# Attention steps of a transformer layer: both score products in one block of row tiles, with exp and maximum split by PSUM bank

## The chip, the cores and the metric

The kernel runs on one core of a Trainium2 chip. A core has TensorE (PE in the profile, its weight loads apart as PEld), VectorE (DVE), ScalarE (ACT), GpSimd (POOL) and SyncE (SP), which meet through semaphores. The metric is the device time in microseconds, lower is better. PSUM, where TensorE writes, has eight banks of 512 float32 values on each of 128 partitions.

## What is computed

One layer for 8 sequences of 128 tokens, hidden size 256, 8 query heads that share one key and value head of size 32, all in float32:

```python
h = ada_rms(x, time_emb, ln1_w, ln1_tw)          # rms norm times w * (1 + t @ tw.T)
q, k, v = h @ Wq.T, h @ Wk.T, h @ Wv.T           # 8 heads of 32, one head of 32, one head of 32
q, k = apply_rope(q, pos_ids), apply_rope(k, pos_ids)
scores = einsum('bkgsd,bktd->bkgst', qg, k) / sqrt(32)
attn = softmax(scores, axis=-1)
ctx = einsum('bkgst,bktd->bkgsd', attn, v)
x = x + ctx @ Wo.T
h = ada_rms(x, time_emb, ln2_w, ln2_tw)
out = x + (silu(h @ Wg.T) * (h @ Wu.T)) @ Wd.T   # inner size 1024
```

## The kernel before

Each engine has its own hand-written order of work; nothing is scheduled by a tool. Engines wait only at the `wait_ge` calls. The program has a start (loads, first norm, sequences 0 to 2), a loop of eight attention **steps** s, one per sequence b, and the feed-forward part, in which two halves of 512 tokens go through gate, up and down products on TensorE.

**The pieces for one sequence b.** `project(b)` (L253) makes q, k and v from the scaled input in a full 128x128 array. DVE's `rotate(b)` (L650 to L663) applies the rotation. `turn_qk(b)` (L264) transposes three times into `y_bank`, and ACT's `take_qk(b)` copies that into `qk_t`. `scores(b)` (L281) computes the scores with queries on partitions, only for the maxima: eight products with 32 contraction rows each, in four **row tiles** of the array that run at once, one head group per PSUM bank of `r_banks`. DVE's `maxima(b)` (L672) reduces them, POOL's `cut_top(b)` (L803, L805) splits the negated maxima into two parts, `turn_top(b)` (L288) transposes them and ACT's `take_top(b)` copies them. `scores_t(b)` computes the same scores with keys on partitions (L297), adds the negated maxima by eight small products with `pick` (L304), both in row tiles, and ACT's `exps(b)` (L490) exponentiates the four banks into `prob`. `values(b)` (L320) multiplies by v and by ones, with 32 output columns each, in four **column tiles**. ACT's `invert_sums(b)` (L494, L498) and DVE's `norm_ctx(b)` (L678) divide by the sums. So TensorE works in three modes: full array, row tiles, column tiles.

**Order and banks before.** In step s TensorE does `scores(s+1)`, `project(s+3)`, `turn_qk(s+2)`, `scores_t(s)`, `values(s-1)`, `turn_top(s+1)`. `scores(s+1)` and `scores_t(s)` write the same 256 columns of the four banks, one after the other: `scores_t(s)` waits until `maxima(s+1)` has read the first (semaphore `top_ready`). `s1_done` and `s2_done` mark the ends of the two products, `exp_done` the end of `exps`, `topcut_ready` that of `cut_top`, `toptr_ready` that of `take_top`.

**The last steps.** Step 5 adds `out_project` (L326) of the first half of the tokens, step 6 `sum_squares` (L334) and `values(4)`, step 7 is `scores_t(7)`, then `values(5)`, `values(6)` and `values(7)`. ACT's `root2(0)` (L517, L519) makes the second norm, DVE's `scale_h2` (L694) scales, and ACT's `cut_h2` and DVE's `rest_h2` (L459 h_h, L699) cut it in two parts, on which `gate_up(0,0)` (L216 to L218), the first product of the feed-forward part, waits.

```python
                mm = pe.matmul(r_banks[:, j, g * S:(g + 1) * S], ...)      # scores, L281
                pe.matmul(r_banks[:, j, 0:QT], ...)                        # scores_t, L297; QT = 256
```

Of the kernel before, what the change touches and what calls it, by code (L numbers as in the profile page):

```python
# [14 lines left out]
P = 128  # L15
# [49 lines left out]
CUTS_BY_STEP = (0, 1, 1, 1, 1, 1, 0, 0)  # L65
# [4 lines left out]
def block_program(nc, smalls, pos, x_t, tw1, tw2, wqkv, weights, consts, out_t):  # L70
    with ExitStack() as ctx:
# [70 lines left out]
        topz_ready, pick_ready, tophi_ready, topcut_ready = sem("topz_ready"), sem("pick_ready"), sem("tophi_ready"), sem("topcut_ready")  # L142
# [4 lines left out]
        sq_ready, sq1_ready, sqsum_ready, ss_done, ln1_ready, rstd1_ready = sem("sq_ready"), sem("sq1_ready"), sem("sqsum_ready"), sem("ss_done"), sem("ln1_ready"), sem("rstd1_ready")  # L147
# [6 lines left out]
        s2_done, exp_done, vl_done = sem("s2_done"), sem("exp_done"), sem("vl_done")  # L154
# [20 lines left out]
        def ss1_cols(n):  # L175
            return (r_banks[:, n, :] if n < 3 else v_bank[:, :]).rearrange("p (b t) -> p b t", t=S)

        def ctx_bank(b):
            return {B - 2: y_bank, B - 1: x_bank[1]}.get(b, v_bank)
# [34 lines left out]
        def _(pe):  # L214
# [18 lines left out]
            def first_squares(n):  # L233
                for i, b in enumerate(ss1_batches[n]):
                    if n < 2:
                        pe.wait_ge((sq_ready, sq1_ready)[n], 1)
                    else:
                        pe.wait_ge(sqsum_ready, b // 2)
                    ks = range(KT) if n < 2 else range(1)
                    for k in ks:  # L240
                        mm = pe.matmul(ss1_cols(n)[:, i, :], square[:, k, toks(b)], ones[:, :], start=k == 0, stop=k == ks[-1])
                mm.then_inc(ss_done, 1)

            def project(b, ks=range(KT)):
# [4 lines left out]
                if b >= 2:  # L249
                    pe.wait_ge(turned_ready, 2 * (b - 1))  # L250
                    pe.wait_ge(v_ready, b - 1)
                for k in ks:
                    mm = pe.matmul(x_bank[b % 2][:, 0:QKV], norm[:, k, toks(b)], wqkv_s[:, k, :], start=k == 0, stop=k == KT - 1)  # L253
# [3 lines left out]
            def turn_qk(b):  # L257
                pe.wait_ge(turned_ready, 2 * (b + 1))
                if b == 1:
                    pe.wait_ge(qk_ready, 1)  # L260
# [47 lines left out]
            def values(b):  # L308
# [610 lines left out]
```

## Time and profile before

| | us |
|---|---|
| median of three runs before | 129.01 (128.91 to 129.08) |
| the profiled execution, its own time | 129.14 |
| its span in the profile | 127.1 |
| first row tiles of the step loop (L281, s = 0) start at | 14.71 |
| `gate_up(0,0)` starts at | 52.55 |

| engine | busy us | share of the span |
|---|---|---|
| PE | 120.0 | 94% |
| DVE | 76.6 | 60% |
| ACT | 56.8 | 45% |
| POOL | 32.7 | 26% |

The profile shows one execution. All times in it count from the start of the span, and the time of the execution is 2.0 us more than the span. In a timeline, each row is a run of like instructions of one engine: start, time from the first start to the last end, engine, line, operation, output and inputs, shape, count. A float32 product shows as two instructions. The end of a product is some time after its last column has gone in, so rows of TensorE overlap, and distances between starts tell how long the array was taken.

### The profile page before, as it was taken

What the parts mean: (1) busy time and instruction counts of PE and PEld (TensorE: products, weight loads), DVE (VectorE), ACT (ScalarE), POOL (GpSimd) and SP (SyncE); (2) the same over time, 40 slices, a digit from 0 to 9 for tenths busy, and PEclk for the clock granted to TensorE, in tenths of its full rate; (3) what the DMA queues carried; (4) which work ended last, traced back from release to release, by engine and by line L of the source; (5) the groups of instructions that cost most, each with busy time, mean ns of one, the idle gap of its engine ahead of it and who ended that gap; (6) DMA issues with size and microseconds to landing.
All of it is one profiled execution on the core that took longest, in us unless ns stands there. A gap on an engine that the chain in (4) does not pass through costs nothing.

```text
span 127.1 us, 2148 instructions
## 1 busy us (share of the span) xinstructions
PE 120.0 (94%) x808; PEld 88.5 (70%) x808; DVE 76.6 (60%) x148; ACT 56.8 (45%) x104; POOL 32.7 (26%) x46
## 2 busy tenths in 40 slices
PE   6979999999989989899999999999999999999990
PEld 6856776667655445585687887877878888878760
DVE  2978995678665333749983955575455552255342
ACT  4488343855782856996083457710121011101100
POOL 1125541055225190019999700000000000000000
PEclk9999999999999999999999999999999999999999
DMA  2899980000000000000000000000210000000004
GB/s 68 229 313 391 391 313 3 0 5 0 0 5 3 0 0 5 0 0 0 0 0 5 0 0 0 0 0 0 110 55 5 0 0 0 0 0 0 3 0 165
DMA packets 5209, 6.57 MB, mean 52 GB/s; under 512 B 720, under 2 KB 3152, under 8 KB 5200
## 3 DMA queue, kind: packets, MB, share of 16 engines
q1 hardware_dynamic: 5056, 6.44, 14.7%
q8 instruction: 6, 0.10, 0.3%
q14 instruction: 3, 0.02, 0.1%
q10 hardware_dynamic: 144, 0.00, 0.1%
HBM read 5.40 MB, written 1.05 MB: 51 GB/s over the span
## 4 chain that ended last, share of the span: by engine, by line
PE 80%; DVE 5%; DMA 4%; ACT 4%; SPq 2%; issue 1%; POOL 1%; DVEq 0%; ACTq 0%; POOLq 0%
PE r_banks L216 12%; PE r_banks L218 12%; PE r_banks L217 12%; PE x_bank L216 6%; PE x_bank L218 6%; PE x_bank L217 6%; PE x_bank L253 4%; PE r_banks L297 4%; DMA x<-in_x_t 4%; PE r_banks L281 3%; PE v_bank L320 3%; DVE top L672 3%; PE x_bank L326 3%; ACT prob L490 2%; PE y_bank L264 2%; PE x_bank L334 2%
## 5 line engine op out<-in xcount | busy, mean ns | idle before, releaser
L216 PE MATMUL r_banks<-h_h,w_h 128*128 128x512 f32 x64 | 25.9, 405 | 0.3 <-DVE h_l L699 0.3
L531 ACT ACTIVATE gate<-r_banks 128x512 f32<-128x512 f32 x16 | 9.4, 597 | 37.1 <-PE r_banks L218 37.1
L218 PE MATMUL r_banks<-h_h,w_l 128*128 128x512 f32 x64 | 25.3, 395 | 0.0
L217 PE MATMUL r_banks<-h_l,w_h 128*128 128x512 f32 x64 | 25.2, 393 | 0.0
L708 DVE TENSOR_TENSOR act<-r_banks,gate 128x512 f32<-128x512 f32 x16 | 11.0, 690 | 21.9 <-PE r_banks L218 16.7
L810 POOL TENSOR_TENSOR w_l<-w_s,w_h 128x512 fp32r<-128x512 f32 x12 | 16.6, 1399 | 24.2 <-ACT w_h L459 24.2
L216 PEld LDWEIGHTS r_banks<-h_h,w_h 128*128 128x128 f32 x64 | 12.0, 188 | 3.7 <-issue 1.0
L712 DVE TENSOR_TENSOR act_l<-act,act_h 128x512 fp32r<-128x512 f32 x16 | 14.0, 873 | 0.5
L218 PEld LDWEIGHTS r_banks<-h_h,w_l 128*128 128x128 f32 x64 | 12.0, 188 | 3.1
L217 PEld LDWEIGHTS r_banks<-h_l,w_h 128*128 128x128 f32 x64 | 12.0, 188 | 3.0 <-issue 0.2
L672 DVE TENSOR_REDUCE top<-r_banks 128x8 f32<-128x1024 f32 x8 | 9.8, 1222 | 5.2 <-PE r_banks L281 4.9
L216 PE MATMUL x_bank<-act_h,w_h 128*128 128x512 f32 x32 | 12.7, 398 | 0.0
L218 PE MATMUL x_bank<-act_h,w_l 128*128 128x512 f32 x32 | 12.6, 395 | 0.0
L217 PE MATMUL x_bank<-act_l,w_h 128*128 128x512 f32 x32 | 12.6, 392 | 0.0
L253 PE MATMUL x_bank<-wqkv_s,norm 128*128 128x320 f32 x32 | 10.5, 451 | 0.8 <-DMA wqkv_s<-in_wqkv 0.8
L490 ACT ACTIVATE prob<-r_banks 128x1024 f32<-128x1024 f32 x8 | 8.2, 1025 | 4.8 <-PE r_banks L304 4.5
L710 DVE CAST act_h<-act 128x512 fp32r<-128x512 f32 x16 | 9.5, 592 | 0.5
L253 PEld LDWEIGHTS x_bank<-wqkv_s,norm 128*128 128x128 f32 x32 | 5.4, 189 | 2.8 <-DMA wqkv_s<-in_wqkv 1.0
L218 PEld LDWEIGHTS x_bank<-act_h,w_l 128*128 128x128 f32 x32 | 6.0, 188 | 1.5
L459 ACT ACTIVATE w_h<-w_s 128x512 fp32r<-128x512 f32 x12 | 7.1, 622 | 0.0
L217 PEld LDWEIGHTS x_bank<-act_l,w_h 128*128 128x128 f32 x32 | 6.0, 188 | 1.5
L216 PEld LDWEIGHTS x_bank<-act_h,w_h 128*128 128x128 f32 x32 | 6.0, 188 | 1.4
(108 smaller groups left out, 169.5 us busy)
## 6 DMA issues: line engine op xcount, KB each, us to landing
w_s<-in_weights SPq DMA_DIRECT2D x13, 256.0 KB, 6.4
x<-in_x_t SPq DMA_DIRECT2D x3, 256.0 KB, 5.5
out_t<-x SPq DMA_DIRECT2D x3, 256.0 KB, 2.1
tw_s<-in_tw SPq DMA_DIRECT2D x2, 256.0 KB, 4.1
wqkv_s<-in_wqkv SPq DMA_DIRECT2D x1, 320.0 KB, 5.0
x<-in_x_t SPq DMA_DIRECT2D x2, 128.0 KB, 2.8
out_t<-x SPq DMA_DIRECT2D x2, 128.0 KB, 1.9
ident<-in_consts SPq DMA_DIRECT2D x1, 64.0 KB, 5.0
```

The lines of the kernel that those rows point to most:

```text
L216: pe.matmul(dst, wh, xh, start=first, stop=False)
L217: pe.matmul(dst, wh, xl, start=False, stop=False)
L218: return pe.matmul(dst, wl, xh, start=False, stop=last)
L253: mm = pe.matmul(x_bank[b % 2][:, 0:QKV], norm[:, k, toks(b)], wqkv_s[:, k, :], start=k == 0, stop=k == KT - 1)
L459: return nc.scalar.activation(dst, src, ACT.Copy)
L490: nc.scalar.activation(prob[:, b % 2, :, :], r_banks[:, :, 0:QT], ACT.Exp, scale=SCALE).then_inc(exp_done, 1)
L531: nc.scalar.activation(gate[:, n % 2, :], r_banks[:, n % 2, :], ACT.Silu).then_inc(g_free, 1)
L672: ve.tensor_reduce(top[:, b % 2, :, :], r_banks[:, :, 0:QT].rearrange("p j (g t) -> p j g t", g=KT), AX.X, ALU.max, negate=True).then_inc( ...
L708: ve.tensor_tensor(act[:, n % 2, :], r_banks[:, 2 + n % 2, :], gate[:, n % 2, :], ALU.mult).then_inc(u_free, 1)
L710: ve.tensor_copy(act_h[:, n % 3, :], act[:, n % 2, :]).then_inc(acth_ready, 1)
L712: ve.tensor_tensor(act_l[:, n % 3, :], act[:, n % 2, :], act_h[:, n % 3, :].bitcast(F32), ALU.subtract).then_inc(actl_ready, 1)
L810: gp.tensor_tensor(w_l[:, n, :], w_s[:, n, :], w_h[:, n, :].bitcast(F32), ALU.subtract).then_inc(wl_ready, 1)
```

## The change

The two score products get different columns of the same four banks: `scores(b)` writes columns 256 to 511, `scores_t(b)` columns 0 to 255. In step s TensorE does both at once: `scores(s+1)`, `scores_t(s)`, then `values(s-1)`, `turn_qk(s+2)`, `project(s+3)`, `turn_top(s+1)`. Since no two engines may touch one bank at a time, `maxima(s+1)` now also waits for `scores_t(s)` (`s2_done`), and ACT and DVE share the four banks by halves: `exps(s)` takes banks 0 and 1 while `maxima(s+1)` takes banks 2 and 3, then they change over, with `expa_done` and the new `topb_ready` between them. So each is two instructions instead of one (`maxima(0)` stays one).

Behind that, values move by a step: `values(4)` goes from step 6 to step 5, `values(5)` to step 6, `values(6)` stays in front of the last one. The contexts of even sequences lie in `v_bank`, of odd ones in `x_bank[1]`, so the projections of sequences 4 to 7 all go to `x_bank[0]`. In the start, `first_squares(2)` moves from `r_banks` to a piece of `y_bank` with 64 columns per sequence and stands behind `turn_qk(0)`; the squares of sequence 1 move from POOL to ACT; `project(2)` loses its wait; `turn_top(0)` stands before `scores(1)`; the sums of squares and scalings around it change places. Five weight cuts (`cut_weights` on ACT, `rest_weight` on POOL) are done in steps 0 to 4 instead of 1 to 5. `invert_sums(6)` stands before `cut_h2(0)` on ACT, where it stood behind it. Line numbers of the changed kernel are some lines higher. The bank names `x_bank[...]` in `rotate` and in `project` become `qkv_bank(b)`, which is not shown in the diff.

```diff
-CUTS_BY_STEP = (0, 1, 1, 1, 1, 1, 0, 0)
+CUTS_BY_STEP = (1, 1, 1, 1, 1, 0, 0, 0)
...
@@ -173,10 +173,17 @@
         ss1_batches = [(0,), (1,), (2, 3), (4, 5, 6, 7)]
...
         def ss1_cols(n):
-            return (r_banks[:, n, :] if n < 3 else v_bank[:, :]).rearrange("p (b t) -> p b t", t=S)
+            if n == 2:
+                return y_bank[:, 3 * S:4 * S].rearrange("p (b t) -> p b t", t=S // 2)
+            return (r_banks[:, n, :] if n < 2 else v_bank[:, :]).rearrange("p (b t) -> p b t", t=S)
+
+        def qkv_bank(b):
+            return x_bank[b % 2 if b < 4 else 0]
 
         def ctx_bank(b):
-            return {B - 2: y_bank, B - 1: x_bank[1]}.get(b, v_bank)
+            return x_bank[1] if b % 2 else v_bank
+
+        half_heads = [slice(0, RG // 2), slice(RG // 2, RG)]
...
                 if b >= 2:
-                    pe.wait_ge(turned_ready, 2 * (b - 1))
-                    pe.wait_ge(v_ready, b - 1)
+                    last = b - 1 if b > 4 else b - 2
+                    pe.wait_ge(turned_ready, 2 * (last + 1))
+                    pe.wait_ge(v_ready, last + 1)
...
             def scores(b):
                 pe.wait_ge(qk_ready, b + 1)
                 if b == 0:
-                    pe.wait_ge(ln1_ready, 3)
-                if b == 1:
-                    pe.wait_ge(top_ready, 1)
+                    pe.wait_ge(ln1_ready, 2)
+                if b >= 1:
+                    pe.wait_ge(top_ready, b)
                 if b >= 2:
                     pe.wait_ge(exp_done, b - 1)
                 for g in range(KT):
                     for j in range(RG):
-                        mm = pe.matmul(r_banks[:, j, g * S:(g + 1) * S], qk_t[row(j), b % 3, g * S:(g + 1) * S],
+                        mm = pe.matmul(r_banks[:, j, QT + g * S:QT + (g + 1) * S], qk_t[row(j), b % 3, g * S:(g + 1) * S],
...
                 mm.then_inc(s1_done, 1)
...
             def scores_t(b):
-                if b + 1 < B:
-                    pe.wait_ge(top_ready, b + 2)
-                else:
+                if b + 1 == B:
+                    pe.wait_ge(top_ready, B)
                     pe.wait_ge(exp_done, B - 1)
...
@@ -309,12 +317,13 @@
                 pe.wait_ge(exp_done, b + 1)
                 if b == 0:
                     pe.wait_ge(ln1_ready, len(ss1_batches))
-                elif b == B - 2:
-                    pe.wait_ge(toptr_ready, B)
-                elif b == B - 1:
+                elif b == 1:
+                    pe.wait_ge(turned_ready, 2 * 4)
+                    pe.wait_ge(v_ready, 4)
+                else:
+                    pe.wait_ge(ctx_ready, b - 1)
+                if b == B - 3:
                     pe.wait_ge(x2_ready, KT)
-                else:
-                    pe.wait_ge(ctx_ready, b)
...
             project(0)
             project(1)
-            first_squares(2)
             pe.wait_ge(gain1_ready, KT)
-            scales(tw2_s, ld_tw2, v_bank, scale2_done, (0,))
+            scales(tw2_s, ld_tw2, v_bank, scale2_done)
             pe.wait_ge(ld_ident, 16)
             turn_qk(0)
             project(2, (0,))
+            pe.wait_ge(qk_ready, 1)
+            first_squares(2)
             scores(0)
-            scales(tw2_s, ld_tw2, v_bank, scale2_done, (1,))
+            project(2, (1,))
             turn_qk(1)
-            project(2, (1,))
+            turn_top(0)
             for s in range(B):
                 if s + 1 < B:
                     scores(s + 1)
-                if s + 3 < B:
+                scores_t(s)
+                if s >= 1:
+                    values(s - 1)
+                if s == 0:
+                    project(3)
+                if s + 2 < B:
+                    turn_qk(s + 2)
+                if s == 0:
+                    pe.wait_ge(gain2_ready, KT)
+                    first_squares(3)
+                if 1 <= s and s + 3 < B:
                     project(s + 3)
-                if s == 0:
-                    turn_top(0)
-                if 1 <= s and s + 2 < B:
-                    turn_qk(s + 2)
                 if s == B - 3:
                     pe.wait_ge(ld_w[0], 16)
-                    pe.wait_ge(ctx_ready, HB)
                     pe.wait_ge(turned_ready, 2 * B)
                     pe.wait_ge(v_ready, B)
+                    pe.wait_ge(ctx_ready, HB)
                     out_project(x_bank[0], 0, 0, wo_done)
-                if s == B - 2:
-                    values(s - 2)
-                scores_t(s)
-                if s == 0:
-                    turn_qk(2)
-                    pe.wait_ge(gain2_ready, KT)
-                    first_squares(3)
-                if 1 <= s < B - 3:
-                    values(s - 1)
-                if s == B - 3:
                     out_project(x_bank[1], 0, 1, wo_done)
                 if s == B - 2:
                     sum_squares()
                 if s + 1 < B:
                     turn_top(s + 1)
-            values(B - 3)
-            values(B - 2)
             values(B - 1)
...
@@ -487,7 +491,11 @@
                 act_e.wait_ge(s2_done, b + 1)
                 if b >= 2:
                     act_e.wait_ge(vl_done, b - 1)
-                nc.scalar.activation(prob[:, b % 2, :, :], r_banks[:, :, 0:QT], ACT.Exp, scale=SCALE).then_inc(exp_done, 1)
+                for i, js in enumerate(half_heads):
+                    if i == 1 and b + 1 < B:
+                        act_e.wait_ge(topb_ready, b + 1)
+                    nc.scalar.activation(prob[:, b % 2, js, :], r_banks[:, js, 0:QT], ACT.Exp,
+                                         scale=SCALE).then_inc((expa_done, exp_done)[i], 1)
...
-            square_x(1)
             nc.scalar.preload_act_table_set(EXP_TABLE)
             root1(1)
+            square_x(2)
+            take_qk(0)
             root1(2)
-            take_qk(0)
-            square_x(2)
+            square_x(3)
             take_qk(1)
-            square_x(3)
+            take_top(0)
+            square_x(4)
             for s in range(B):
-                if s == 0:
-                    take_top(0)
-                if 1 <= s and s + 2 < B:
-                    take_qk(s + 2)
                 if s == B - 2:
                     square_x2(0, 1)
-                    invert_sums(s - 2)
                 if s == B - 1:
                     root2(0)
                 exps(s)
+                if s + 2 < B:
+                    take_qk(s + 2)
                 if s == 0:
-                    take_qk(2)
                     root1(3)
-                if 1 <= s < B - 3:
+                if s >= 1:
                     invert_sums(s - 1)
                 if s == B - 3:
                     square_x2(0, 0)
@@ -577,8 +583,6 @@
                     take_top(s + 1)
                 cut_weights(CUTS_BY_STEP[s])
             cut_h2(0)
-            invert_sums(B - 3)
-            invert_sums(B - 2)
             invert_sums(B - 1)
...
             def maxima(b):
                 dve.wait_ge(s1_done, b + 1)
+                if b >= 1:
+                    dve.wait_ge(s2_done, b)
                 if b >= 2:
                     dve.wait_ge(topcut_ready, b - 1)
-                ve.tensor_reduce(top[:, b % 2, :, :],
-                                 r_banks[:, :, 0:QT].rearrange("p j (g t) -> p j g t", g=KT), AX.X, ALU.max,
-                                 negate=True).then_inc(top_ready, 1)
+                for i, js in enumerate(half_heads[::-1] if b >= 1 else [slice(0, RG)]):
+                    if i == 1:
+                        dve.wait_ge(expa_done, b)
+                    ve.tensor_reduce(top[:, b % 2, js, :],
+                                     r_banks[:, js, QT:2 * QT].rearrange("p j (g t) -> p j g t", g=KT), AX.X, ALU.max,
+                                     negate=True).then_inc(topb_ready if b >= 1 and i == 0 else top_ready, 1)
...
@@ -747,31 +756,29 @@
             scale_turn(1)
             rotate(1)
             maxima(0)
+            gain(v_bank, C_LN2, gain2, scale2_done, 1, gain2_ready)
             scale_turn(2)
-            gain(v_bank, C_LN2, gain2, scale2_done, KT, gain2_ready)
-            multiply(2)
+            rotate(2)
             for s in range(B):
                 if s == B - 3:
                     norm_ctx(s - 2)
                 if s == B - 2:
                     residual1(0, 1)
+                    norm_ctx(s - 2)
                 if s + 1 < B:
                     maxima(s + 1)
-                if s == 0:
-                    add_turned(2)
+                if 2 <= s < B - 3:
+                    norm_ctx(s - 2)
                 if s == 1:
                     scale_turn(3)
-                if 2 <= s < B - 3:
-                    norm_ctx(s - 2)
                 if s + 3 < B:
                     rotate(s + 3)
                 if s == B - 3:
                     residual1(0, 0)
-                if s == B - 2:
+                if s == B - 1:
                     norm_ctx(s - 2)
             scale_h2(0)
             rest_h2(0)
-            norm_ctx(B - 3)
             norm_ctx(B - 2)
             norm_ctx(B - 1)
...
-                pool.wait_ge(sq_ready, p + 1)
+                pool.wait_ge(sq_ready, p + 2)
...
-            square_x1()
             pool.wait_ge(gain1_ready, KT)
             scale_x(1)
             add_squares(1)
             scale_x(2)
-            add_squares(2)
             pool.wait_ge(topz_ready, 1)
             cut_top(0)
+            add_squares(2)
             add_squares(3)
```

TensorE in step 2, before. `r_banks<-qk_t` 128x128 is `scores`, 128x256 is `scores_t`, `wqkv_s,norm` is `project`, `turned` is `turn_qk`, `prob` is `values`, `y_bank<-ident,top_cut` is `turn_top`; shapes leave out that row tiles use 32 rows:

```order
L281 MATMUL r_banks<-qk_t 128x128 x8
L253 MATMUL x_bank<-wqkv_s,norm 128x320 x2
L264 MATMUL y_bank<-ident,turned 128x128 x3
L297 MATMUL r_banks<-qk_t 128x256 x4
L304 MATMUL r_banks<-top_t,pick 128x128 x8
L320 MATMUL v_bank<-prob,v 32x256 x4
L320 MATMUL v_bank<-prob,ones 32x256 x4
L288 MATMUL y_bank<-ident,top_cut 128x128
L281 MATMUL r_banks<-qk_t 128x128 x8
```

The same step after:

```order
L290 MATMUL r_banks<-qk_t 128x128 x8
L305 MATMUL r_banks<-qk_t 128x256 x4
L312 MATMUL r_banks<-top_t,pick 128x128 x8
L329 MATMUL x_bank<-prob,v 32x256 x4
L329 MATMUL x_bank<-prob,ones 32x256 x4
L273 MATMUL y_bank<-ident,turned 128x128 x3
L262 MATMUL x_bank<-wqkv_s,norm 128x320 x2
L297 MATMUL y_bank<-ident,top_cut 128x128
L290 MATMUL r_banks<-qk_t 128x128 x8
```

The full-array products now stand together; the array changes its mode three times a step (to column tiles, to the full array, to row tiles), where it changed five times.

ACT from the second norm to the feed-forward part, before (`rstd` is `root2`, `prob` is `exps(7)`, `h_h` is `cut_h2`):

```order
L517 ACTIVATE rstd<-x_bank,eps 128x512
L519 ACTIVATE rstd<-rstd 128x512
L490 ACTIVATE prob<-r_banks 128x1024
L459 ACTIVATE h_h<-h 128x512 x2
L494 ACTIVATE sum_ln<-v_bank 128x256
L498 ACTIVATE sum_inv<-sum_ln 128x256
```

The same place after:

```order
L525 ACTIVATE rstd<-x_bank,eps 128x512
L527 ACTIVATE rstd<-rstd 128x512
L497 ACTIVATE prob<-r_banks 128x512 x2
L502 ACTIVATE sum_ln<-v_bank 128x256
L506 ACTIVATE sum_inv<-sum_ln 128x256
L463 ACTIVATE h_h<-h 128x512 x2
```

One exp became two, and the inversion of sequence 6's sums moved ahead of the two cuts.

## Rows read from the trace of the kernel before

**Rows 1.** The page's part 2: TensorE's granted clock in 40 slices of the span.

```profile
PEclk9999999999999999999999999999999999999999
```

**Rows 2.** Timeline of TensorE, step 2: start us, length us, line, tile, count.

```profile
28.34 0.73 PE L281 MATMUL r_banks<-qk_t 32*128 32x128 f32 x16
29.00 1.34 PE L253 MATMUL x_bank<-wqkv_s,norm 128*128 128x320 f32 x4
30.18 0.49 PE L264 MATMUL y_bank<-ident,turned 128*128 128x128 f32 x3
30.60 0.71 PE L297 MATMUL r_banks<-qk_t 32*128 32x256 f32 x8
...
31.42 0.64 PE L320 MATMUL v_bank<-prob,v 128*32 128x256 f32 x8
...
32.42 0.33 PE L288 MATMUL y_bank<-ident,top_cut 128*128 128x128 f32 x1
32.70 0.73 PE L281 MATMUL r_banks<-qk_t 32*128 32x128 f32 x16
```

**Rows 3.** Line 253 between 20 and 37 us: least, median, longest ns.

```profile
L253 PE MATMUL x_bank<-wqkv_s,norm x16: 432/433/537, 20.3 to 34.3; 128*128 128x320 f32 x16
```

**Rows 4.** Timeline of TensorE in the start.

```profile
0.99 3.35 PE L222 MATMUL r_banks<-ones 128*128 128x128 f32 x14 [0.99 <-POOL ones L791]
...
12.44 0.73 PE L281 MATMUL r_banks<-qk_t 32*128 32x128 f32 x16
...
18.13 1.06 PE L241 MATMUL v_bank<-ones,square 128*128 128x128 f32 x8
...
19.64 0.73 PE L281 MATMUL r_banks<-qk_t 32*128 32x128 f32 x16
```

**Rows 5.** Timeline of DVE: start, length, line, tile.

```profile
10.51 0.28 DVE L663 TENSOR_TENSOR turned<-x_bank,by_sin 128x128 f32<-128x128 f32 x1
...
13.23 1.23 DVE L672 TENSOR_REDUCE top<-r_banks 128x8 f32<-128x1024 f32 x1
...
30.60 0.45 DVE L650 TENSOR_TENSOR by_sin<-x_bank,turn 128x288 f32<-128x288 f32 x1
...
31.95 0.28 DVE L663 TENSOR_TENSOR turned<-x_bank,by_sin 128x128 f32<-128x128 f32 x1
```

**Rows 6.** Timeline of POOL, the cut of the maxima after line 672's end at 21.66.

```profile
21.72 0.25 POOL L803 CAST top_cut<-top 128x8 fp32r<-128x8 f32 x1 [3.30 <-DVE top L672]
22.05 0.21 POOL L805 TENSOR_TENSOR top_cut<-top,top_cut 128x8 fp32r<-128x8 f32 x1
```

**Rows 7.** Timeline of ACT: step 2, and from the second norm on.

```profile
31.53 1.02 ACT L490 ACTIVATE prob<-r_banks 128x1024 f32<-128x1024 f32 x1 [0.33 <-PE r_banks L304]
...
49.12 0.63 ACT L519 ACTIVATE rstd<-rstd 128x512 f32<-128x512 f32 x1
50.13 1.02 ACT L490 ACTIVATE prob<-r_banks 128x1024 f32<-128x1024 f32 x1 [0.39 <-PE v_bank L320]
51.05 1.14 ACT L459 ACTIVATE h_h<-h 128x512 fp32r<-128x512 f32 x2
52.09 0.37 ACT L494 ACTIVATE sum_ln<-v_bank 128x256 f32<-128x256 f32 x1
...
52.83 0.37 ACT L494 ACTIVATE sum_ln<-y_bank 128x256 f32<-128x256 f32 x1
```

**Rows 8.** Timeline of TensorE from step 5 to the feed-forward part.

```profile
37.05 0.73 PE L281 MATMUL r_banks<-qk_t 32*128 32x128 f32 x16
38.13 0.52 PE L264 MATMUL y_bank<-ident,turned 128*128 128x128 f32 x3 [0.36 <-ACT top_t L459]
...
45.21 0.71 PE L297 MATMUL r_banks<-qk_t 32*128 32x256 f32 x8 [0.35 <-DVE top L672]
...
48.12 0.71 PE L297 MATMUL r_banks<-qk_t 32*128 32x256 f32 x8
...
52.55 0.48 PE L216 MATMUL r_banks<-h_h,w_h 128*128 128x512 f32 x1 [0.27 <-DVE h_l L699]
```

More of the change, by code:

```diff
@@ L153, in block_program @@
         s1_done, top_ready, tt_done, toptr_ready = sem("s1_done"), sem("top_ready"), sem("tt_done"), sem("toptr_ready")
-        s2_done, exp_done, vl_done = sem("s2_done"), sem("exp_done"), sem("vl_done")
+        s2_done, expa_done, exp_done, vl_done = sem("s2_done"), sem("expa_done"), sem("exp_done"), sem("vl_done")
         ln_ready, inv_ready, ctx_ready = sem("ln_ready"), sem("inv_ready"), sem("ctx_ready")
@@ L235, in first_squares @@
                     if n < 2:
-                        pe.wait_ge((sq_ready, sq1_ready)[n], 1)
+                        pe.wait_ge(sq_ready, n + 1)
                     else:
@@ L240, in first_squares @@
                     for k in ks:
-                        mm = pe.matmul(ss1_cols(n)[:, i, :], square[:, k, toks(b)], ones[:, :], start=k == 0, stop=k == ks[-1])
+                        mm = pe.matmul(ss1_cols(n)[:, i, :], square[:, k, toks(b)], ones[:, 0:S // 2 if n == 2 else S],
+                                       start=k == 0, stop=k == ks[-1])
                 mm.then_inc(ss_done, 1)
@@ L249, in project @@
                 if b >= 2:
-                    pe.wait_ge(turned_ready, 2 * (b - 1))
-                    pe.wait_ge(v_ready, b - 1)
+                    last = b - 1 if b > 4 else b - 2
+                    pe.wait_ge(turned_ready, 2 * (last + 1))
+                    pe.wait_ge(v_ready, last + 1)
                 for k in ks:
-                    mm = pe.matmul(x_bank[b % 2][:, 0:QKV], norm[:, k, toks(b)], wqkv_s[:, k, :], start=k == 0, stop=k == KT - 1)
+                    mm = pe.matmul(qkv_bank(b)[:, 0:QKV], norm[:, k, toks(b)], wqkv_s[:, k, :], start=k == 0, stop=k == KT - 1)
                     if k == KT - 1:
@@ L259, in turn_qk @@
                 if b == 1:
-                    pe.wait_ge(qk_ready, 1)
+                    pe.wait_ge(ln1_ready, 3)
                 if b >= 2:
@@ L459, in copy, with square_x @@
                 return nc.scalar.activation(dst, src, ACT.Copy)
-            def square_x(p):
-                act_e.wait_ge(ld_x[p + 1 if p else 0], 16)
-                r = toks(2 * p, 2) if p else toks(0)
+            def square_x(n):
+                act_e.wait_ge(ld_x[n], 16)
+                r = toks(n) if n < 2 else toks(2 * n - 2, 2)
                 nc.scalar.activation(square[:, :, r], x[:, :, r], ACT.Square).then_inc(sq_ready, 1)
@@ L544, in _ @@
             root1(0)
+            square_x(1)
             nc.scalar.preload_act_table_set(SIN_TABLE)
@@ L646, in multiply @@
             def multiply(b):
-                src = x_bank[b % 2][:, 0:NR * HD].rearrange("p (h a d) -> p h a d", h=NR, a=2)
+                src = qkv_bank(b)[:, 0:NR * HD].rearrange("p (h a d) -> p h a d", h=NR, a=2)
                 dve.wait_ge(qkv_done, b + 1)
@@ L656, in add_turned @@
             def add_turned(b):
-                ve.tensor_scalar(v[:, b, :], x_bank[b % 2][:, NR * HD:QKV], rstd1[:, b:b + 1], None, ALU.mult).then_inc(v_ready, 1)
+                ve.tensor_scalar(v[:, b, :], qkv_bank(b)[:, NR * HD:QKV], rstd1[:, b:b + 1], None, ALU.mult).then_inc(v_ready, 1)
                 dve.wait_ge(cos_ready, b + 1)
@@ L660, in add_turned @@
                     dve.wait_ge(turn_done, b - 1)
-                ve.tensor_tensor(turned[:, b % 2, 0:HEADS, :].rearrange("p h d -> p (h d)"), x_bank[b % 2][:, 0:HEADS * HD],
+                ve.tensor_tensor(turned[:, b % 2, 0:HEADS, :].rearrange("p h d -> p (h d)"), qkv_bank(b)[:, 0:HEADS * HD],
                                  by_sin[:, b % 2, 0:HEADS, :, :].rearrange("p h a d -> p (h a d)"), ALU.add).then_inc(turned_ready, 1)
                 ve.tensor_tensor(turned[:, b % 2, HEADS:HEADS + RG, :],
-                                 x_bank[b % 2][:, HEADS * HD:NR * HD].unsqueeze(1).to_broadcast([P, RG, HD]),
+                                 qkv_bank(b)[:, HEADS * HD:NR * HD].unsqueeze(1).to_broadcast([P, RG, HD]),
                                  by_sin[:, b % 2, HEADS, :, :].rearrange("p a d -> p (a d)").unsqueeze(1).to_broadcast([P, RG, HD]),
```

7 lines of the change are left out of this document (2 added, 5 removed).

## The prediction, written before the changed kernel ran

> **What bounds the kernel now.** I read the page first: TensorE is busy for 94% of the span, at the granted clock of 2.4 GHz in every slice [rows 1]. Then the timeline of TensorE in one step of the attention loop [rows 2]. The reader is to see that no row there has an idle time behind it: a step takes 32.70 - 28.34 = 4.36 us, and TensorE ends it. So exp and maximum are hidden, and the question is what in those 4.36 us is not product work. The work is known from products in one mode: eight records of 128 columns take 1.06 us, so one takes (1.06 - 0.275)/7 = 0.11 us [rows 4], where 0.275 is the length of one, whose last 0.16 overlaps the next. Two projections are 1.34 us, of which the first record has 537 ns where the others have 433 [rows 3]: behind row tiles the first weight load is not hidden, 0.10 us. The distances then say where the rest is [rows 2]:
> - `scores`: 0.66 to the next start. Four rounds of 0.11 are 0.45, the first starts 0.10 late for its weights, and 0.11 is left before the array takes the next mode.
> - `project` 1.18, `turn_qk` 0.42 (three at 0.107 and 0.10 at the end), `scores_t` with the maxima 0.82, `values` 1.00, `turn_top` 0.28.
> So a change between full array and row tiles costs about 0.2 us, 0.1 for emptying the array and 0.1 for a weight load in the open.
>
> **The steady steps, part by part.** Merging the two score products removes one change to the full array and one back. Behind `scores`, 0.66 becomes 0.45 (saved 0.21), and between `turn_qk` and the row tiles 0.20 goes. New step: 0.45 + 0.82 + 1.00 + full array (0.05 open weights, 0.32, 1.08, 0.11, 0.10 at the end, and 0.02) = 3.95 us, against 4.36. **0.41 saved per step.**
>
> What could be late in a step of 3.95 us, from its start? The row block's last product is out 0.45 + (31.53 - 30.60) = 1.38 us after the start, and both exp and maxima start there [rows 2, 7]. Half a maxima: 128 elements take 0.28 and 1,024 take 1.23 [rows 5], so 512 take about 0.69. Half an exp: 1.02 for 1,024, and two cuts of 512 take 1.14 together, so 0.62 [rows 7]. Two halves of maxima follow each other by 0.60 and end at 1.41 + 1.29 = 2.70, `cut_top` adds 0.07 + 0.33 + 0.21 + 0.04 = 0.65 [rows 6]. ACT's second half waits for DVE's first and ends at about 2.8; its other work (copy of q and k, two inversions, copy of the maxima, a cut) ends 0.4 us before the next exp. DVE is the tight one. `rotate(s+3)` begins when the projection is out, at 3.93, and takes 31.95 - 30.60 + 0.20 = 1.55 [rows 5] to where the next can start, 5.48. The maxima of the next step could start at 3.95 + 1.41 = 5.36. So they start 0.12 late, their cut is ready at 5.48 + 1.29 + 0.6 = 7.37, and TensorE wants it for the weights of `turn_top` at 3.95 + 3.45 = 7.40. That fits by 0.03 us, and 0.1 more before the array itself stands still. I take zero for it; the range holds more. The array in tiles for 1.27 us on end has no other waits: the small products' maxima are there 0.2 us before they are wanted.
>
> Are the weight loads hidden inside the merged block? 16 records of `scores` in four tiles take 0.73 us in all [rows 4]: that is 0.10 + 4 x 0.11 + the last one's tail of 0.16, so the weight loads of rounds 2 to 4 are hidden although they go to the same four row groups. A page speaks against that: "TensorE: Matmul & The Clock Gate" (Trainium skill, Part 3, "The mechanism") says that a weight load overlaps running products only where the row group differs. By that rule each round would pay 0.11 more, 1.1 us instead of 0.73, and so would the seam inside the merged block; the trace disagrees. The seam, which no row of before shows, is a rival below.
>
> **The start.** `scales` now run in one piece, where `first_squares(2)` waited for POOL. `turned(0)` is ready at 10.79 [rows 5], `turn_qk(0)` follows at 10.95, and its copy ends at 11.97, about 0.4 earlier than now. `first_squares(2)` (four weight loads of 0.11, whatever its columns) comes between, so `scores(0)` starts at 12.60 instead of 12.44 [rows 4]. From there: maxima start 13.23 - 12.44 = 0.79 later and take 1.23 [rows 4, 5], 14.62; cut 0.58, 15.20; `turn_top(0)` and the change to row tiles 0.26, 15.46; row block 1.27, 16.73; `project(3)` 1.17, transposes 0.32, `first_squares(3)` 0.90, 19.12; `turn_top(1)` 0.21, **19.33 for step 1, against 19.64** [rows 4]: 0.31 saved. TensorE stands about 0.9 us before 15.2. `maxima(1)`, its cut (18.74) and the copy for `turn_top(1)` (18.96) are in time by 0.06 us. The squares of sequence 1 on ACT cost nothing, the projection waits for its weights anyway; the Sin table comes 0.42 later, and DVE waits for `ident` then.
>
> **The last steps.** Four steps at 0.41 give 1.64; step 5 starts at 19.33 + 4 x 3.95 = 35.13 against 37.05 [rows 8]. Steps 5 and 6 together take 48.12 - 37.05 = 11.07. They hold two stalls, 0.42 before `turn_qk(7)` (38.13 - 37.05 - 0.66) and 0.36 before `scores_t(6)` [rows 8]. Both go, since what they wait for is now asked for later. Step 5 merges (-0.41) and takes in `values(4)` with its changes of mode (+1.03). Step 6 has `values(5)` where it had `values(4)`, and the two changes between `values(4)` and its neighbours in row tiles become one after the merged block (-0.38). Together 11.07 - 0.42 - 0.36 - 0.41 + 1.03 - 0.38 = 10.53. So step 7 starts at 35.13 + 10.53 = 45.66 against 48.12 [rows 8]: 2.46 saved.
>
> Step 7 gives some back. Before, `exps(7)` waited until 50.13 for `values(5)`, 0.4 after `root2(0)` [rows 7], and the two cuts followed at 51.05. Now the chain of ACT is alone: `turn_top(7)` out, copy of the maxima at 45.77, `root2(0)` from 45.94 to 47.29 (its two instructions as long as now), `exps(7)` in two pieces from 47.20 (0.50 + 0.50 to the next start, where one piece had 0.92), then the new place of `invert_sums(6)`, 52.83 - 52.09 = 0.74 [rows 7], and the first cut at 48.94. `gate_up(0,0)` stood 52.55 - 51.05 = 1.50 behind it [rows 7, 8], so it starts at **50.44 against 52.55**. From there TensorE is the bound with no gap, the five weight cuts are all done, and the feed-forward part keeps its length. From step 7 that is 4.78 where it was 4.43: 0.35 given back.
>
> **Sum.** 0.31 + 1.64 + 0.54 - 0.35 = 2.1 us (from the unrounded starts, 52.55 - 50.44 = 2.11; 0.54 is 11.07 - 10.53). Against the profiled execution's own 129.14 that is 127.0; that execution is 0.13 above the median of 129.01, so the forecast is 126.9 us. Its own range is 126.4 to 127.4: each of start and end may be 0.25 off.
>
> **Rivals.**
> - *The maxima come too late.* DVE needs 0.12 us in a step that it does not have, and if each half of exp or maxima costs 0.1 more than I take (another semaphore trip between the halves), each of the steps 1 to 4 stretches by 0.1 to 0.25. For it: the change makes DVE and ACT wait for each other inside the banks. Against it: the halves end at nearly the same time. It gives 126.9 + 0.15 x 4 = 127.5 us.
> - *The seam pays a weight load.* Between the last round of `scores` and the first of `scores_t`, whose products are longer, the load into the same row group stays in the open, 0.11 in each of seven steps: 126.9 + 0.8 = 127.7. Against it are the hidden rounds of `scores` [rows 4]. (It is what the rule of the Trainium skill's page would do here.)
> - *Changes of mode are not what the distances show*: that the merged block, half of it small pieces, takes as long as the two apart (1.48 instead of 1.27), since records start as they are issued, and only the 0.20 on the other side goes. 126.9 + 7 x 0.21 = 128.4.
> - *Slower: a half costs as much as a whole.* If 512 elements of maxima took 1.23 too, DVE would need 2.46 + 1.55 and one division of a context, over 4.3, in each step, and two steps would go through projection, rotation, maxima, cut and `turn_top` in about 8.7 us. The steady gain is then gone, the start loses 0.9 less 0.31 and the last exp 0.4 more: 129.9. It decides from about 1.05 us per half; the rows of 128 and 1,024 elements speak against it.
> - *The clock falls in the stall before 15.2.* At 1.2 GHz 14 records of the same kind took 3.35 us in the start, against 0.11 each at 2.4 GHz [rows 4]. Each microsecond of work done low costs one more; with two of them nothing of the gain is left: 128.9. Against it: the array now stands 0.36 and 0.35 us in steps 5 and 6 [rows 8] and keeps its clock in every slice [rows 1]; 0.9 in one piece is not in the trace after the first microsecond.
>
> **Chances.** The forecast 0.64, the late maxima 0.17, the seam 0.05, no saving behind `scores` 0.06, slower halves 0.03, the clock 0.05 (half of it within 0.2%). The range 126.3 to 127.9 takes in the first three. A measurement can tell about 0.2%, 0.26 us, from no change: faster 0.93, the same 0.03, slower 0.04.
>
> **What the profile would show.** Right: starts of the row block 3.95 apart in steps 1 to 4, with `scores` 0.45 before `scores_t`; no idle time of TensorE inside them; step 1 at 19.3, step 5 at 35.1, step 7 at 45.7, `gate_up(0,0)` at 50.4. A late DVE shows as idle time before `turn_top` released by POOL. A seam shows as 0.55 between `scores` and `scores_t`. Wrong from the ground: a distance of 4.3 with no idle time, or a granted clock under one behind 15 us.

## The result and the profile after

The changed kernel takes 126.9 us in the median of four runs (126.73 to 127.31). The kernel before, run beside it, took 128.96 (128.91 to 129.08), so the ratio is 0.984, with a 95% interval from 0.982 to 0.986. The profiled execution took 126.87 us with a span of 124.9 (129.14 and 127.1 before).

The page's part 1 and the clock row of its part 2:

```profile
PE 117.4 (94%) x808; PEld 87.9 (70%) x808; DVE 75.6 (61%) x155; ACT 57.9 (46%) x113; POOL 32.5 (26%) x45
...
PEclk9999999999999999999999999999999999999999
```

The granted clock is 2.4 GHz in every slice, as before [rows 1]. TensorE is busy 2.6 us less, although it does the same products in as many records (x808). That this is the time at changes of mode, which the profile counts as busy, is tested below (e1 and e2).

Busy time by stretch, with the borders at the starts of step 1, step 5, step 7 and `gate_up(0,0)`. Columns: stretch, its length, then busy us (and instructions) of PE, PEld, DVE, ACT and POOL, then TensorE's clock, DMA share and GB/s:

```profile
0.00:19.20 19.20, 16.68 (x126) 13.97 (x126) 14.22 (x48) 11.28 (x24) 5.97 (x15) 1.00 0.84 282
19.20:35.01 15.81, 15.81 (x225) 10.74 (x225) 11.36 (x30) 12.60 (x30) 7.17 (x13) 1.00 0.01 2
35.01:45.58 10.57, 10.57 (x115) 5.86 (x114) 6.56 (x14) 6.59 (x15) 4.15 (x7) 1.00 0.01 3
45.58:50.29 4.71, 2.96 (x50) 1.48 (x49) 2.13 (x4) 4.51 (x11) 0.00 (x0) 1.00 0.00 0
50.29:124.90 74.61, 71.36 (x298) 55.85 (x298) 41.29 (x62) 22.93 (x36) 15.22 (x11) 1.00 0.04 15
```

| stretch | before [rows 4, 8] | after | difference | predicted |
|---|---|---|---|---|
| start, to step 1 | 19.64 | 19.20 | -0.44 | -0.31 |
| steps 1 to 4 | 17.41 | 15.81 | -1.60 | -1.64 |
| steps 5 and 6 | 11.07 | 10.57 | -0.50 | -0.54 |
| step 7, to `gate_up(0,0)` | 4.43 | 4.71 | +0.28 | +0.35 |
| the rest | 74.55 | 74.61 | +0.06 | 0 |

The differences add up to -2.20 us, which is the difference of the spans. They are of one execution each.

The kernel before begins its steps 0 to 3 at 14.71, 19.64, 23.99 and 28.34, so what [rows 2] and the first row of [rows 7] show is its step 3, not step 2. Timeline of TensorE in step 3 of the changed kernel, and the next step's start:

```profile
27.16 0.73 PE L290 MATMUL r_banks<-qk_t 32*128 32x128 f32 x16
27.70 0.61 PE L305 MATMUL r_banks<-qk_t 32*128 32x256 f32 x8
27.95 0.54 PE L312 MATMUL r_banks<-top_t,pick 32*128 32x128 f32 x8
28.42 0.64 PE L329 MATMUL v_bank<-prob,v 128*32 128x256 f32 x8
28.87 0.61 PE L329 MATMUL v_bank<-prob,ones 128*32 128x256 f32 x8
29.42 0.55 PE L273 MATMUL y_bank<-ident,turned 128*128 128x128 f32 x3
29.80 1.24 PE L262 MATMUL x_bank<-wqkv_s,norm 128*128 128x320 f32 x4
30.88 0.27 PE L297 MATMUL y_bank<-ident,top_cut 128*128 128x128 f32 x1
31.08 0.73 PE L290 MATMUL r_banks<-qk_t 32*128 32x128 f32 x16
```

The step takes 31.08 - 27.16 = 3.92 us, where it took 4.36: the row block 1.26, `values` 1.00, the full-array products 1.66. The open weight load has moved from the projection (1.34 before, 1.24 now) to `turn_qk` (0.49, now 0.55), since that is now the first product in the full array. The group of `scores_t` is 0.61 long where it was 0.71: its weights load under `scores`.

The same stretch on DVE and ACT, the halves:

```profile
28.71 1.28 DVE L681 TENSOR_REDUCE top<-r_banks 128x4 f32<-128x512 f32 x2
```

```profile
28.53 0.60 ACT L497 ACTIVATE prob<-r_banks 128x512 f32<-128x512 f32 x1 [0.47 <-PE r_banks L312]
29.42 0.60 ACT L497 ACTIVATE prob<-r_banks 128x512 f32<-128x512 f32 x1 [0.30 <-DVE top L681]
```

Both halves of the maxima take 1.28 together (0.68 each by the lengths of the single records), each half of exp 0.60. DVE starts 0.18 later than ACT, since it ends the rotation of another sequence first, and nothing on TensorE waits for it here.

TensorE's waits behind the first 8 us of the span, with releaser, us in total, times and longest:

```profile
PE r_banks L223 <- DVE h_l L708: 1.0, 1, 1.0
PE y_bank L297 <- POOL top_cut L812: 0.9, 1, 0.9
PE x_bank L329 <- ACT prob L497: 0.8, 1, 0.8
```

The second is the stall in the start. The third is in step 7, and the first is before the first product of the feed-forward part. The stalls of steps 5 and 6 [rows 8] are gone.

### The profile page after: what moved, and what is told of

Same layout as the page of the kernel before. It is cut to its first block, busy times and chain, and to the rows that moved or that the text cites. A ratio compares the mean times of both kernels' runs of the same rounds, so it can differ in the third digit from the quotient of the medians.

```text
span 124.9 us, 2166 instructions
## 1 busy us (share of the span) xinstructions
PE 117.4 (94%) x808; PEld 87.9 (70%) x808; DVE 75.6 (61%) x155; ACT 57.9 (46%) x113; POOL 32.5 (26%) x45
## 4 chain that ended last, share of the span: by engine, by line
PE 86%; DMA 4%; ACT 3%; DVE 2%; SPq 1%; issue 1%; POOL 0%; DVEq 0%; POOLq 0%
PE r_banks L223 12%; PE r_banks L225 12%; PE r_banks L224 12%; PE x_bank L262 7%; PE x_bank L223 6%; PE x_bank L225 6%; PE x_bank L224 6%; PE r_banks L290 4%; DMA wqkv_s<-in_wqkv 4%; PE x_bank L335 3%; PE y_bank L273 2%; PE r_banks L305 2%; PE v_bank L329 2%; PE x_bank L329 2%; PE x_bank L343 2%; PE v_bank L335 1%
## 5 line engine op out<-in xcount | busy, mean ns | idle before, releaser
L681 DVE TENSOR_REDUCE top<-r_banks 128x4 f32<-128x512 f32 (+1 forms) x15 | 10.2, 720 | 2.8 <-issue 1.8
L497 ACT ACTIVATE prob<-r_banks 128x512 f32<-128x512 f32 x16 | 9.4, 596 | 4.9 <-PE r_banks L312 2.5
L719 DVE CAST act_h<-act 128x512 fp32r<-128x512 f32 x16 | 8.8, 548 | 0.5
```

The costliest lines, as they stand in the source:

```text
L497: nc.scalar.activation(prob[:, b % 2, js, :], r_banks[:, js, 0:QT], ACT.Exp, scale=SCALE).then_inc((expa_done, exp_done)[i], 1)
L681: ve.tensor_reduce(top[:, b % 2, js, :], r_banks[:, js, QT:2 * QT].rearrange("p j (g t) -> p j g t", g=KT), AX.X, ALU.max, negate=True).th ...
L719: ve.tensor_copy(act_h[:, n % 3, :], act[:, n % 2, :]).then_inc(acth_ready, 1)
```

## The experiments

All are edits of the changed kernel. Those sent together ran on one chip with the kernel before: e1, e2, e3 and e7 beside 129.02 us, e4, e5, e6 and e8 beside 129.24. Each ratio below is to that time. The changed kernel (0.984) did not run beside them, so a difference to it is taken from two ratios, or from steps of the profiled executions.

**What does a change of mode cost?** e1 puts a product of 128 columns in the full array between `scores` and `scores_t` in steps 2 to 5, so the row block is torn apart again (four times two changes). e2 does the same four products where the array is full anyway. Their results are not used.

```diff
 e1, in step s
                 if s + 1 < B:
                     scores(s + 1)
+                if 2 <= s < B - 2:
...
+                    pe.matmul(ctx_bank(s - 1)[:, 0:S], ones[:, :], ones[:, :], start=True, stop=True)
                 scores_t(s)
 e2, in project(b), and once before out_project
+                if b >= 5:
+                    pe.matmul(x_bank[0][:, 0:S], ones[:, :], ones[:, :], start=True, stop=True)
                 for k in ks:
```

> The changed kernel with one more product in the full array (128 x 128 of ones, its result overwritten, so it adds work that nothing needs) in the middle of the row block, between the two score products, in steps 2 to 5. Theory (a change between full array and row tiles costs 0.2 us): 0.22 for the product's two records and 2 x 0.2 for the two changes, 0.62 in each of four steps, 2.5 us in all, so about 129.4 us. Rival (what is saved is not the changes of mode but something of the order or of the records' starts): 0.22 in each of four steps, 0.9 us, about 127.8, the same as the next run.

> The changed kernel with the same additional product in the same four steps, but among the full-array work, in front of the projection (in step 5 in front of the output projection). Both theories: 0.22 in each of four steps, 0.9 us, about 127.8 us. The difference to the run with the product inside the row block is the price of eight changes of mode: 1.6 us by the theory, none by the rival.

Measured: e1 129.8 us (129.12 to 131.39; 1.006, interval 1.003 to 1.009), e2 128.12 (127.77 to 128.3; 0.993, 0.991 to 0.995). Timelines of TensorE in step 2, first e1, then e2:

```profile
23.74 0.73 PE L290 MATMUL r_banks<-qk_t 32*128 32x128 f32 x16
24.40 0.49 PE L424 MATMUL x_bank<-ones 128*128 128x128 f32 x2
24.82 0.71 PE L305 MATMUL r_banks<-qk_t 32*128 32x256 f32 x8
...
28.30 0.73 PE L290 MATMUL r_banks<-qk_t 32*128 32x128 f32 x16
```

```profile
23.54 0.73 PE L292 MATMUL r_banks<-qk_t 32*128 32x128 f32 x16
24.09 0.61 PE L307 MATMUL r_banks<-qk_t 32*128 32x256 f32 x8
...
26.19 0.39 PE L262 MATMUL x_bank<-ones 128*128 128x128 f32 x2
...
27.69 0.73 PE L292 MATMUL r_banks<-qk_t 32*128 32x128 f32 x16
```

A step takes 4.56 in e1 and 4.15 in e2, and TensorE waits for nothing in either. The product itself costs 4.15 - 3.93 = 0.22 us in the full array, and 0.41 more between row tiles, 0.205 for each change of mode. `scores_t` is 0.71 long again behind the full array and stays at 0.61 behind `scores`. From step 2 to step 6 the two differ by 1.62 us for eight changes; the spans differ by 1.8, since e1's start was 0.2 longer, and the medians by 1.7. TensorE is busy 120.0 us in e1 and 118.5 in e2, so the profile counts most of the time of the changes as busy. So the price of a change between row tiles and the full array is shown, and that it is the modes and not the number of products. Changes to and from column tiles were not tried.

**Are the halves needed?** e3 takes `maxima(s+1)` over all four banks first and `exps(s)` behind it.

```diff
-                for i, js in enumerate(half_heads):
-                    if i == 1 and b + 1 < B:
-                        act_e.wait_ge(topb_ready, b + 1)
...
+                if b + 1 < B:
+                    act_e.wait_ge(top_ready, b + 2)
+                nc.scalar.activation(prob[:, b % 2, :, :], r_banks[:, :, 0:QT], ACT.Exp, scale=SCALE).then_inc(exp_done, 1)
```

> The changed kernel without the halves: DVE takes the maxima of all four banks in one instruction, then ACT the exp of all four. Theory: exp then begins at 1.41 + 1.23 + 0.05 = 2.7 us after the start of a step and ends at 3.7, the copy of q and k behind it ends at 4.15, and turn_top, which TensorE wants at 3.7, waits for it. Steps 0 to 4 get about 4.5 us long instead of 3.93, 0.5 each, 2.6 us in all: about 129.5 us, the gain gone. The idle time must stand before turn_top and be released by ACT. Rival (exp is hidden well enough either way, as ACT is busy for 46% only): within 0.5 us of the changed kernel.

Measured: 130.8 us (130.2 to 131.83; 1.015, 1.010 to 1.020), slower than the kernel before. Timelines of ACT and TensorE in e3:

```profile
27.61 1.02 ACT L496 ACTIVATE prob<-r_banks 128x1024 f32<-128x1024 f32 x1 [1.74 <-DVE top L676]
28.53 0.48 ACT L463 ACTIVATE qk_t<-y_bank 128x384 f32<-128x384 f32 x1
```

```profile
33.94 0.73 PE L290 MATMUL r_banks<-qk_t 32*128 32x128 f32 x16
...
38.26 0.30 PE L297 MATMUL y_bank<-ident,top_cut 128*128 128x128 f32 x1 [0.43 <-ACT qk_t L463]
38.49 0.73 PE L290 MATMUL r_banks<-qk_t 32*128 32x128 f32 x16
```

The exp waits for the whole maxima, the copy of q and k queues behind the exp, and `turn_top`, which writes into the same bank, waits for that copy: 4.55 us per step (38.49 - 33.94). That is more than the 4.36 of before, so without the halves the merged block gives back more than the modes save. `gate_up(0,0)` comes at 53.72, 3.43 behind the changed kernel; 0.44 of that lies before step 0, which the edit does not touch. The other 1.5 us of this execution are the clock: two of e3's four executions have a mean granted clock of 0.984 (131.83, this one, and 131.15), the other two of 0.996 and 1.0 (130.2 and 130.45), and these two are the fair measure. Part 2 of e3's page, and its timeline of TensorE behind the loop:

```profile
PEclk9999999999999999869999999999999999999998
```

```profile
53.72 0.58 PE L223 MATMUL r_banks<-h_h,w_h 128*128 128x512 f32 x1 [0.99 <-DVE h_l L703]
...
54.95 0.63 PE L223 MATMUL r_banks<-h_h,w_h 128*128 128x512 f32 x1
55.38 0.63 PE L224 MATMUL r_banks<-h_l,w_h 128*128 128x512 f32 x1
...
58.37 0.39 PE L224 MATMUL r_banks<-h_l,w_h 128*128 128x512 f32 x1
58.60 0.40 PE L225 MATMUL r_banks<-h_h,w_l 128*128 128x512 f32 x1
```

Products of one shape start 0.43 apart at 55 us, at a granted clock of 0.50, and 0.23 apart at 58, at 1.00. From `gate_up(0,0)` on it takes 76.1 instead of 74.6.

**How tight is DVE?** The prediction left it 0.03 us. e7 puts `norm_ctx` before the maxima in steps 2 to 4, so each comes a division later.

```diff
+                if 2 <= s < B - 3:
+                    norm_ctx(s - 2)
                 if s + 1 < B:
                     maxima(s + 1)
-                if 2 <= s < B - 3:
-                    norm_ctx(s - 2)
```

> The changed kernel with the division of a context (norm_ctx, 0.41 us, 0.33 to the next start) before the maxima instead of behind them on DVE in steps 2 to 4. Theory (DVE's maxima are the next bound; the cut of the maxima is ready 0.15 us before TensorE needs it): the maxima start 0.33 later, turn_top is late by about 0.15 to 0.25, three steps: +0.5 us, about 127.4, with idle time before turn_top released by POOL. Rival (DVE has a margin of half a microsecond, as its 61% busy share suggests): no change, 126.9.

Measured: 127.32 us (127.01 to 128.82; 0.990, 0.983 to 0.996). The interval is too wide to tell 126.9 from 127.4; the profiled execution (span 124.9, as the changed kernel's) does. Timelines of POOL and TensorE in e7, steps 2 and 3:

```profile
26.57 0.20 POOL L812 TENSOR_TENSOR top_cut<-top,top_cut 128x8 fp32r<-128x8 f32 x1
...
30.61 0.20 POOL L812 TENSOR_TENSOR top_cut<-top,top_cut 128x8 fp32r<-128x8 f32 x1
```

```profile
26.91 0.27 PE L297 MATMUL y_bank<-ident,top_cut 128*128 128x128 f32 x1
27.11 0.73 PE L290 MATMUL r_banks<-qk_t 32*128 32x128 f32 x16
...
30.86 0.33 PE L297 MATMUL y_bank<-ident,top_cut 128*128 128x128 f32 x1
31.12 0.73 PE L290 MATMUL r_banks<-qk_t 32*128 32x128 f32 x16
```

A cut that ends 0.14 before `turn_top` (26.77 to 26.91) costs nothing, and 0.11 in step 4 neither (3.93); one that ends 0.05 before it lengthens the step by 0.08 (31.12 - 27.11 = 4.01). So the expectation failed: of the three steps only step 3 got longer, by 0.08 and not by 0.15 to 0.25, and no idle time shows. In the changed kernel the same cut ends at 30.53 and `turn_top` starts at 30.88:

```profile
30.33 0.20 POOL L812 TENSOR_TENSOR top_cut<-top,top_cut 128x8 fp32r<-128x8 f32 x1
```

Of these 0.35, some 0.2 are margin. So in steps 2 to 4 the late maxima were no near miss: they had 0.2 us to spare and not 0.03, and a whole division more, 0.33, costs at most 0.08. In step 1 they were late (see "Open" below).

**Which of the side moves counted?** e6 puts the weight cuts back into steps 1 to 5. It was also to tell whether POOL's weight cut holds up step 1, which takes 4.03 us.

```diff
-CUTS_BY_STEP = (1, 1, 1, 1, 1, 0, 0, 0)
+CUTS_BY_STEP = (0, 1, 1, 1, 1, 1, 0, 0)
```

> The changed kernel with the five weight cuts of ACT and POOL in steps 1 to 5 as before the change, instead of 0 to 4. In the changed kernel's step 1 the maxima start 0.4 us later than the exp that has the same release, and POOL has begun a weight cut just then; the step is 4.03 us long, the next ones 3.93. Theory (POOL's cut holds up DVE's start): the maxima of that step start at 20.7, the step gets 0.1 shorter, 126.8 us. Rival (the delay has another cause): they start at 21.0 again. In both cases the rest keeps its time.

Measured: 127.47 us (127.23 to 128.13; 0.988, 0.985 to 0.990). The expectation failed twice. Step 1 is as long as without the edit (4.05), and its maxima start as late, so the cause isn't there. And step 6 has a new stall. Timelines of POOL and TensorE in e6:

```profile
42.78 1.28 POOL L817 TENSOR_TENSOR w_l<-w_s,w_h 128x512 fp32r<-128x512 f32 x1 [3.56 <-ACT w_h L463]
44.01 2.04 POOL L826 TENSOR_TENSOR h<-x,gain 128x512 f32<-128x512 f32 x2
45.99 0.20 POOL L810 CAST top_cut<-top 128x8 fp32r<-128x8 f32 x1
```

```profile
46.53 0.33 PE L297 MATMUL y_bank<-ident,top_cut 128*128 128x128 f32 x1 [0.48 <-POOL top_cut L812]
```

The weight cut stands in POOL's queue ahead of the two gains of the second norm, and those ahead of `cut_top(7)`, which so begins at 45.99 instead of 44.08. Steps 5 and 6 take 11.27 instead of 10.57. So the one line of the table is worth 0.7 us by the profiles and 0.45 by the two ratios (0.988 and 0.984 of 129, whose intervals leave it open by some 0.4), which the prediction did not price. The profiled execution is the slowest of e6's six; its start is 0.5 us longer too, as e1's is without this edit.

**Two better orders.** e4 puts `invert_sums(6)` back behind `cut_h2(0)`. e5 moves `project(3)` from step 0 into the stall before `turn_top(0)`. e8 does both.

```diff
 e4, ACT
-                if s >= 1:
+                if 1 <= s < B - 1:
                     invert_sums(s - 1)
...
             cut_h2(0)
+            invert_sums(B - 2)
             invert_sums(B - 1)
 e5, TensorE
+            project(3)
             turn_top(0)
...
-                if s == 0:
-                    project(3)
```

> The changed kernel with the inversion of sequence 6's sums (0.74 us on ACT) behind the two cuts of the second norm instead of before them. Theory (ACT's chain copy, norm, exp, inversion, cut sets the start of gate_up(0,0), and from there TensorE has no gap): gate_up starts 0.74 us earlier, at 49.55, and the kernel takes 126.2 us. Rival (the inversion is hidden behind the scaling on DVE, or its delay costs the late output projection later on): no change, 126.9.

> The changed kernel with the projection of sequence 3 (1.08 us) moved into TensorE's stall before turn_top(0). Theory: the stall of 0.9 us is filled, but turn_top(1) at the end of step 0 then waits for the maxima and their cut (ready at 18.64, it starts at 18.99 now), so only about 0.3 us of it arrive: 126.6 us, and the idle time reappears before turn_top(1), released by POOL. Rival (TensorE is the bound everywhere, so filled idle time is gained in full): 0.9 us, 126.0.

> The changed kernel with both the late inversion and the early projection of sequence 3. The two touch different ends, so their gains add: 0.74 + 0.3, 125.9 us by the theory; 126.9 by the rivals of the late inversion, 125.3 if a filled stall is gained in full.

Measured: e4 126.33 us (125.92 to 126.75; 0.978, 0.975 to 0.980), e5 126.79 (126.34 to 128.3; 0.982, 0.979 to 0.985), e8 126.03 (125.69 to 126.35; 0.976, 0.973 to 0.978). e8 has the lowest median, but its interval and e4's overlap. Timelines of TensorE, in e4 from step 7 on and in e5 at step 1:

```profile
45.48 0.71 PE L305 MATMUL r_banks<-qk_t 32*128 32x256 f32 x8
...
49.46 0.47 PE L223 MATMUL r_banks<-h_h,w_h 128*128 128x512 f32 x1 [0.27 <-DVE h_l L709]
```

```profile
18.56 0.33 PE L297 MATMUL y_bank<-ident,top_cut 128*128 128x128 f32 x1 [0.58 <-POOL top_cut L811]
18.82 0.73 PE L290 MATMUL r_banks<-qk_t 32*128 32x128 f32 x16
```

In e4 step 7 takes 3.98 instead of 4.71, which gives back all of the 0.74 of the inversion's two instructions. In e5 the first stall is filled and the time turns up again, for the most part, as a stall before `turn_top(1)`: counted from `scores(0)`, step 1 comes 6.52 instead of 6.81 later, 0.29 saved. In the medians that is less than they scatter. e8's trace has both: 6.53 from `scores(0)` to step 1, and 3.99 for step 7.

## Why the prediction was right

The forecast was 126.9 us, and 126.9 was measured. The mechanism held; that the number fits to the tenth is partly luck. In the traces start and step 7 came out 0.13 and 0.07 us better than forecast, and the steps between them and the rest 0.14 worse. Point by point:

- **The modes, 0.41 us per step.** Right, and the cause is shown by e1 and e2, not only by the length of the step. Steps 2, 3 and 4 take 3.93, 3.92 and 3.93, against 3.95. Step 1 takes 4.03, since the maxima are late there (below).
- **No load in the open at the seam.** Right: the row block takes 1.26 against 1.27, and line 305's group is 0.10 shorter than line 297's was in [rows 2]. The rule of "TensorE: Matmul & The Clock Gate" (Trainium skill, Part 3, "The mechanism"), by which it would have taken longer, because weights overlap running products only in another row group, does not hold for these tiles. But the marker that I gave for the seam was wrong. `scores` and `scores_t` start 0.55 apart, which I had named as the sign of a seam: the start of the first record of `scores` holds its own open weight load of 0.10, as [rows 3] shows for the projection, and I counted four rounds only. The length of the block tells it, and the length of the group's records.
- **DVE fits.** Right in steps 2 to 4, wrong in the margin: 0.2 us and not 0.03 (e7). The chain itself was 0.05 faster than I took (cut ready 3.37 after the step's start, predicted 3.42), and TensorE wants the cut about 0.13 later than I took. The sum also took 0.65 for the cut in one place and 0.6 in the other, a difference larger than the margin of 0.03; 0.54 was measured, from the maxima's end at 29.99 to 30.53. In step 1 DVE did not fit, for a cause that was not in the sum. A half of the maxima took 0.68 (0.69 predicted), a half of exp 0.60 (0.62). e3 shows that the halves are what keeps both off the path.
- **The start, 0.31 saved.** 0.44 was measured, in part by luck. The projections began at 7.54 instead of 7.80 because `wqkv_s` landed sooner, which varies from run to run (7.42 to 7.99 in the experiments) and is no part of the change; counted from the projections, 0.18 was saved (11.66 to step 1, 11.84 before). In the six profiled executions whose start is the changed kernel's, step 1 begins between 19.08 and 19.70, so one of them can't tell 0.31 from 0.18. The stall before `turn_top(0)` is 0.89, as predicted, and behind it the row block takes 1.26 as everywhere, so the clock did not fall in it.
- **Steps 5 and 6, 10.53.** 10.57. Both stalls went as said. What I did not price is that this needed the weight cuts out of step 5 (e6).
- **Step 7 gives back 0.35.** 0.28, and e4 shows the cause: with the inversion behind the cuts step 7 is 3.98 long, 0.45 shorter than before, and the inversion ahead of them adds 0.73.
- **Rivals.** Slower halves, a seam and unchanged modes are out by the rows above. Late maxima came true in one step of four and cost 0.1 there, where the rival had 0.15 in each. The granted clock held in the four executions of the changed kernel (0.995 to 1.0); that it can fall behind the loop is seen in e3. The 14 slow records of the start [rows 4], which the prediction puts at 1.2 GHz, stand at a granted clock of 1.00 in the profile, so that row does not show what made them slow.

**Open:** why the maxima of step 1 are late. They start 1.04 after the small products have begun, where those of steps 0 and 6, which wait for the same products, start 0.64 and 0.63 after them, and e3's single one in step 1 0.63. What follows from it shows: the cut ends at 22.91, 0.06 before `turn_top`, and the step takes 4.03, 0.1 more than the others, as in e7's step 3. Timelines of DVE, POOL and TensorE, changed kernel:

```profile
21.03 1.29 DVE L681 TENSOR_REDUCE top<-r_banks 128x4 f32<-128x512 f32 x2 [1.42 <-issue]
```

```profile
22.71 0.20 POOL L812 TENSOR_TENSOR top_cut<-top,top_cut 128x8 fp32r<-128x8 f32 x1
```

```profile
22.97 0.33 PE L297 MATMUL y_bank<-ident,top_cut 128*128 128x128 f32 x1
```

The profile names no releaser of the maxima, and e6 excludes POOL's weight cut. In every kernel with the halves they are as late (1.04 to 1.06). No other cause was tried.

## What to carry to other kernels

Count how often a loop changes the tiling of the array: here each change between row tiles and the full array cost 0.2 us, half of it a weight load in the open, and it can be read off the distances between starts although no idle time is shown. To put two products side by side in one bank, the engines that read them have to share the banks by pieces; one whole reader behind the other cost more than the merged block saved (e3). And price every line that moves along with the main idea, in the queue of each engine: the place of one weight cut was worth about half a microsecond here, that of one inversion on ACT 0.7.

## What I had not expected of the hardware

- The weights of row tiles load under running products of the same row groups even where these are of another length: records of 374 to 376 ns on line 305, where the first behind a change of mode has 478.
- In e3's profiled execution TensorE stood 0.41 to 0.48 us in each of five steps, then 0.71 and 0.99, and its granted clock went down to 1.2 GHz behind that for some 3.4 us. In the changed kernel's it stood 0.77 and 0.99 at the same place, with no stalls in steps 1 to 6, and stayed at 2.4 GHz. The stalls in the steps do not decide it: two other executions of e3 kept 0.996 and 1.0, and two of e1, one of e5 and one of e7, which have no such stalls, show a mean granted clock of 0.983 or 0.984. All six low ones are among the 38 executions of kernels that wait 0.99 before `gate_up(0,0)`; the 37 of kernels that wait 0.27 there (before, e4, e8) have none. That is a count and no experiment: only e3's trace shows where the clock fell.
- A cut of the maxima that ended 0.11 us or more before the product that uses it as weights cost nothing; at 0.05 and 0.06 the step was 0.08 and 0.1 longer.
